# Second layer norm emitted chunk by chunk inside the output projection, with the buffers of y2 and of the projection's result exchanged

## The chip, the cores and the metric

The kernel runs on the 8 cores of one Trainium2 chip. Each core computes 1024 of the 8192 tokens; every core reads all the weights, and no core waits for another. The metric is the device time in microseconds (us) of the slowest core. TensorE is called PE in the profile, VectorE DVE, ScalarE ACT, GpSimd POOL and SyncE SP.

## The reference

Input x has 4 x 2048 tokens of width D = 2048. The attention part has 16 heads of 128 columns; the FFN is 8192 wide.

```python
q, v = x @ Wq, x @ Wv
new = lam * prev + vt                        # scan over tokens, per head
y = q * states
y = (y - mu) * rsqrt(var + 1e-5) * ln_g + ln_b
y = y * silu(x @ Wg)
x = layernorm(x + y @ Wo)                    # the second layer norm
h = silu(x @ gate_w.T) * (x @ up_w.T)
x = layernorm(x + h @ w_down.T)
```

## The kernel before, in words

The program is written engine by engine. Each `@blk.tensor`, `@blk.vector` and so on appends instructions to that engine's queue, in the order in which the Python code emits them, and an engine executes its queue in that order. Counting semaphores (`tick`, `wait_ge`) join the engines, and the table `mil` keeps the count that an event has. There is no scheduler.

A core's 1024 tokens are NCH = 8 chunks of 128. SBUF holds four large bf16 buffers of 128 partitions: `tbuf` (the transposed activations that the matmuls read), `bbuf`, `qbuf` and `vbuf`. PSUM has seven banks `p[0]` to `p[6]` and `ptr`; transposes go to `ptr` and `p[6]` in turn (`tp_bank`). `wtb` lets PE wait until a bank's last reader is done.

The stages in order are: load and transpose x; projections q, v and the gates g (a silu of each gate goes to `bbuf`), with the scan beside g; the first layer norm's statistics (L690 to L770); y2; the output projection; the second layer norm; the FFN; the last layer norm.

y2 (L772 to L804) is normalization, scale and shift, and the product with the gate, four DVE operations on 128x512 (L788, L790, L792, L797), first for all 16 tiles of the first 512 tokens, then for the second. It reads y from `qbuf` and the gate from `bbuf`, and L797 writes into `bbuf`.

The output projection (L841 to L900) multiplies y2 by Wo, whose 8 panels of 256 columns come in two halves of four, as only four fit. For each half, for each chunk ci, for each panel pl there is a group of 16 matmuls of 128x256 into a bank from `wo_banks`, and DVE evicts it with a CAST (L889). Groups take the banks in turn. The matmul of step k waits for the y2 tile k. The panels of the second half are loaded as the last chunk's groups of the first half are done with each slot (L857). Behind the last panel of a chunk in the second half, `emit_ln2A(ci)` puts into DVE's queue L826, which adds x (loaded by SP into `sscr`, two slots in turn) and sums the rows, and L835, which sums the squares.

The second layer norm stands behind the whole projection, as two loops over the chunks. The first (L902 to L937) makes mean and variance of a chunk out of small DVE operations of 128x1 (L908 to L917), a square root on ACT (L924) and the reciprocal on DVE (L930, L934). The second (L940 to L989) normalizes the chunk on DVE (L946), transposes it on PE in two groups of eight (L971), and copies it on DVE to `tbuf` (L986). The FFN's first matmul (L1047) waits for the last of these copies, `x2T_done`. POOL issues its first weights when the projection's matmuls are done (L1007).

Of the kernel before, what the change touches and what calls it, by code (L numbers as in the profile page):

```python
# [38 lines left out]
def build_program(c: Cfg):  # L39
# [92 lines left out]
    def dwait(eng_obj, key):  # L132
        name, v = key
        eng_obj.wait_ge(ds[name][0], v)
# [14 lines left out]
    mil = {}  # L149
# [131 lines left out]
    @blk.vector  # L281
    def _(v):
        v.wait_ge(sV, mil["llbc"])
        v.wait_ge(sP, mil["ident"])
        for h in range(H):
            v.tensor_scalar_mul(sscr[:, h * 128:(h + 1) * 128],
                                tscr[:, 0:128], llbc[:, h:h + 1])
            inst = v.tensor_scalar_mul(sscr[:, 2048 + h * 128:2048 + (h + 1) * 128],
                                       tscr[:, 128:256], llbc[:, h:h + 1])
        mil["dmul_all"] = tick(inst, "V")  # L290

# [10 lines left out]
    @blk.scalar  # L302
    def _(sc):
        sc.wait_ge(sP, mil["dmask_all"])
        for h in range(H):
            sc.activation(decay[:, h * 128:(h + 1) * 128],
                          sscr[:, h * 128:(h + 1) * 128], AF.Exp)
            inst = sc.activation(wpow[:, h * 128:(h + 1) * 128],
                                 sscr[:, 2048 + h * 128:2048 + (h + 1) * 128],
                                 AF.Exp)  # L310
        mil["decay_done"] = tick(inst, "S")

# [17 lines left out]
    @blk.scalar  # L330
    def _(sc):
        sc.wait_ge(sV, mil["rmul_all"])
        for st in range(NCH):
            inst = sc.activation(sscr[:, 2048 + st * H:2048 + (st + 1) * H],
                                 sscr[:, st * H:(st + 1) * H], AF.Exp)
        mil["rexp_all"] = tick(inst, "S")

    @blk.vector
    def _(v):
        v.wait_ge(sS, mil["rexp_all"])  # L340
        for st in range(NCH):
            inst = v.tensor_scalar_mul(wredT[:, st * H:(st + 1) * H],
                                       sscr[:, 2048 + st * H:2048 + (st + 1) * H],
                                       llbc[:, H:H + 1])
        mil["wred_done"] = tick(inst, "V")

# [426 lines left out]
    for n2 in range(NN2):  # L773
        for pi in range(NPAN):
            for dtl in range(NDT):
                dt = pi * NDT + dtl
                ggrp = pi * NDT * NN2 + dtl * NN2 + n2

                @blk.vector
                def _(v, dt=dt, n2=n2, ggrp=ggrp):  # L780
                    if first_y2[0]:
                        first_y2[0] = False
                        v.wait_ge(sT, mil["l1bc_done"])
                    v.wait_ge(sS, mil[("gsil", ggrp)])
# [12 lines left out]
                    inst = v.tensor_mul(gsl, tmp, gsl)  # L797
                    mil[("y2", ggrp)] = tick(inst, "V")
                if n2 == NN2 - 1:
                    mil[("y2dt", dt)] = cnt["V"]  # L800
        mil[("y2h", n2)] = cnt["V"]
# [4 lines left out]
    def emit_ln2A(ci):  # L806
# [14 lines left out]
        @blk.vector  # L821
        def _(v, ci=ci, xsl=xsl, mc=mc):
            dwait(v, mil[("xld", ci)])
            v.wait_ge(sV, mil[("attn_ci", ci)])
            rsl = qbuf[:, ci * D:(ci + 1) * D]
            inst = v.scalar_tensor_tensor(rsl, rsl, 1.0, sscr[:, xsl:xsl + D],  # L826
                                          ALU.mult, ALU.add,
                                          accum_out=mscr[:, mc:mc + 1])
            mil[("l2res", ci)] = tick(inst, "V")

        @blk.vector
        def _(v, ci=ci, mc=mc):
            v.wait_ge(sV, cnt["V"])
            rsl = qbuf[:, ci * D:(ci + 1) * D]
            inst = v.scalar_tensor_tensor(sqscr[:, 0:D], rsl, 1.0, rsl,  # L835
                                          ALU.mult, ALU.mult,
                                          accum_out=mscr[:, mc + 1:mc + 2])
            mil[("l2sq", ci)] = tick(inst, "V")


    wo_banks = [4, 5, 6]  # L841
    ogrp = 0
    PH = min(4, NPAN)
    NHALF = NPAN // PH
    for pl in range(PH):
        @blk.gpsimd
        def _(g, pl=pl):
            if pl == 0:
                g.wait_ge(sT, mil[("gpdone", NPAN - 1)])
            mil[("wop", pl)] = panel_dma(g, "o", pl, pl)  # L850

    for half in range(NHALF):
        if half >= 1:
            for pl in range(PH):
                @blk.gpsimd
                def _(g, half=half, pl=pl):
                    g.wait_ge(sT, mil[("wo_slot_free", half - 1, pl)])  # L857
                    mil[("wop", half * PH + pl)] = panel_dma(
                        g, "o", half * PH + pl, pl)
        for ci in range(NCH):  # L860
            n2c = ci // (NCH // NN2)
            for pl in range(PH):
                pi = half * PH + pl
                bk = wo_banks[ogrp % 3]

                @blk.tensor
                def _(t, half=half, ci=ci, pl=pl, pi=pi, bk=bk, n2c=n2c,
                      ogrp=ogrp):
                    if ci == 0:
                        dwait(t, mil[("wop", pi)])  # L870
                    wtb(t, bk)
                    for k in range(KT):
                        gk = (k // NDT) * NDT * NN2 + (k % NDT) * NN2 + n2c
                        t.wait_ge(sV, mil[("y2", gk)])
                        inst = t.matmul(  # L875
                            p[bk][:, 0:PW],
                            bbuf[:, k * TOK + ci * 128: k * TOK + (ci + 1) * 128],
                            warena[:, pl * WSL + k * PW: pl * WSL + (k + 1) * PW],
                            start=(k == 0), stop=(k == KT - 1))
                    mil[("omm", ogrp)] = tick(inst, "T")  # L880
                    bank_w[bk] = ("T", cnt["T"])
                    if ci == NCH - 1:
                        mil[("wo_slot_free", half, pl)] = cnt["T"]

                @blk.vector
                def _(v, ci=ci, pi=pi, bk=bk, ogrp=ogrp):
                    v.wait_ge(sT, mil[("omm", ogrp)])
                    v.wait_ge(sV, mil[("y2dt", ((ci + 1) * D - 1) // TOK)])
                    tick(v.tensor_copy(  # L889
                        qbuf[:, ci * D + pi * PW: ci * D + (pi + 1) * PW],  # L890
                        p[bk][:, 0:PW]), "V")
                    mil[("oev", ogrp)] = cnt["V"]
                    bank_r[bk] = ("V", cnt["V"])
                    if pi == NPAN - 1:
                        mil[("attn_ci", ci)] = cnt["V"]
                ogrp += 1
                if pi == NPAN - 1:
                    emit_ln2A(ci)
    mil[("opdone", NPAN - 1)] = cnt["T"]
    mil["attn_done"] = cnt["V"]  # L900

    for ci in range(NCH):  # L902
        mc = ci * 8

        @blk.vector
# [22 lines left out]
        def _(v, ci=ci, mc=mc):  # L928
# [11 lines left out]
    for ci in range(NCH):  # L940
# [12 lines left out]
        for g2 in range(ntg):  # L953
# [24 lines left out]
            def _(v, ci=ci, g2=g2, gpar=gpar):  # L978
# [3 lines left out]
                for j in range(8):  # L982
                    dt = g2 * 8 + j
                    if dt >= KT:
# [2 lines left out]
                        tbuf[:, dt * TOK + ci * 128: dt * TOK + (ci + 1) * 128],  # L987
                        bank[:, j * 128:(j + 1) * 128])
                mil[("l2tev", ci * ntg + g2)] = tick(inst, "V")  # L989
    mil["x2T_done"] = cnt["V"]  # L990
    bank_r[6] = ("V", mil["x2T_done"])
    bank_r[7] = ("V", mil["x2T_done"])
# [360 lines left out]
```

## Time and profile before

| | us |
|---|---|
| median of 2 runs | 2266.5 (2265.37 to 2267.63) |
| the profiled execution, own time | 2267.9 |
| span of its slowest core, core 6 | 2266.4 |
| spans of all cores | 2251.4 to 2266.4 |
| PE busy in it | 1917.9 (85%) |
| DVE busy | 577.6 (25%) |
| ACT busy | 343.1 (15%) |

The span goes from a core's first instruction to its last. Times in the trace are counted from the span's start. A busy PE is a modelled figure, as matmuls overlap; idle time in brackets behind a row of the timeline is that of its engine ahead of the row, with what ended it.

### The profile page before, as it was taken

To read this page: it belongs to the slowest core of one execution; us is meant where nothing else is said; L and a number is where in the kernel's file an instruction comes from. 1 tells how busy PE (TensorE), PEld (TensorE's weight loads), DVE (VectorE), ACT (ScalarE), POOL (GpSimd) and SP (SyncE) were. 2 spreads that over 40 slices of the span, in tenths; PEclk is the share of its full clock that TensorE was granted. 3 is DMA by queue.
4 is the path that set the end of the run, shared out by engine and by line. 5 is a ranking of instruction groups with operands and counts; after the bars stand their busy time and mean duration, and the time that the engine had idled before them with its cause. 6 is when DMAs were issued, how large, how long until landed. Compare 5 with 4: busy or idle time off the path is not lost.

```text
span 2266.4 us, 25392 instructions; the slowest of 8 cores (2251.4 to 2266.4 us)
## 1 busy us (share of the span) xinstructions
PE 1917.9 (85%) x9898; PEld 964.8 (43%) x9898; DVE 577.6 (25%) x1351; ACT 343.1 (15%) x402; POOL 110.1 (5%) x230
## 2 busy tenths in 40 slices
PE   4898999931679299999999999999999999996640
PEld 2346864400456244444444444444444444442210
DVE  4212234578416511001111111111011011111064
ACT  0100014400000222222111211211211211200002
POOL 1000000000000000000000000000000000000000
PEclk9999999965889599999999999999999999998775
DMA  7751334330043224446444443543543543422303
GB/s 119 123 93 26 69 57 75 65 84 0 1 79 109 37 51 80 75 79 108 75 74 75 78 80 66 93 75 57 93 75 56 94 78 62 84 38 47 65 0 148
DMA packets 32453, 161.04 MB, mean 71 GB/s; under 512 B 3668, under 2 KB 3668, under 8 KB 22100
## 3 DMA queue, kind: packets, MB, share of 16 engines
q0 software_dynamic: 29744, 142.62, 36.1%
q1 hardware_dynamic: 2596, 16.79, 2.0%
q8 instruction: 85, 1.39, 0.2%
q14 instruction: 28, 0.23, 0.0%
HBM read 293.62 MB, written 8.39 MB: 133 GB/s over the span
## 4 chain that ended last, share of the span: by engine, by line
PE 81%; DVE 9%; DMA 5%; issue 2%; ACT 2%; DVEq 0%; POOL 0%; ACTq 0%; POOLq 0%; SPq 0%
PE p L1047 20%; PE p L1141 20%; PE p L1078 20%; PE p L875 6%; PE p L492 5%; PE p L590 5%; PE p L370 4%; DMA warena<-wd_t 2%; DMA bbuf<-x_loc 2%; DMA warena<-wo 1%; DVE sqscr L790 1%; DVE sqscr L788 1%; DVE bbuf L797 1%; DVE sqscr L792 1%; DVE mscr L1196 1%
## 5 line engine op out<-in xcount | busy, mean ns | idle before, releaser
L1047 PE MATMUL p<-tbuf,warena 128*128 128x512 bf16 x2048 | 464.7, 380 | 1.7 <-DVE tbuf L986 1.7
L1078 PE MATMUL p<-tbuf,warena 128*128 128x512 bf16 x2048 | 462.9, 379 | 0.0
L1065 ACT ACT_TABLE_LOAD x128 | 164.2, 1283 | 1009.4 <-PE p L1047 1009.4
L1047 PEld LDWEIGHTS p<-tbuf,warena 128*128 128x128 bf16 x2048 | 200.7, 98 | 244.8 <-issue 4.7
L1078 PEld LDWEIGHTS p<-tbuf,warena 128*128 128x128 bf16 x2048 | 200.4, 98 | 241.6
L1141 PE MATMUL p<-warena,vbuf 128*128 128x512 bf16 x1024 | 233.9, 392 | 39.0 <-DMA warena<-wd_t 37.9
L875 PE MATMUL p<-warena,bbuf 128*128 128x256 bf16 x1024 | 150.5, 286 | 100.0 <-DVE bbuf L797 43.6
L1141 PE MATMUL p<-warena,qbuf 128*128 128x512 bf16 x1024 | 222.3, 379 | 0.0
L1157 DVE TENSOR_TENSOR bbuf<-bbuf,p 128x512 bf16<-128x512 bf16 x128 | 88.1, 688 | 404.3 <-PE p L1141 404.3
L1141 PEld LDWEIGHTS p<-warena,vbuf 128*128 128x128 bf16 x1024 | 102.0, 100 | 170.2 <-issue 56.7
L875 PEld LDWEIGHTS p<-warena,bbuf 128*128 128x128 bf16 x1024 | 103.0, 101 | 148.9 <-issue 109.0
L1141 PEld LDWEIGHTS p<-warena,qbuf 128*128 128x128 bf16 x1024 | 100.2, 98 | 120.8
L1098 DVE TENSOR_TENSOR qbuf<-sscr,p 128x512 bf16<-128x512 f32 x64 | 44.0, 687 | 401.7 <-PE p L1078 401.7
L1098 DVE TENSOR_TENSOR vbuf<-sscr,p 128x512 bf16<-128x512 f32 x64 | 44.0, 687 | 398.3 <-PE p L1078 398.3
L370 PE MATMUL p<-tbuf,warena 128*128 128x512 bf16 x512 | 114.2, 387 | 10.6 <-DVE qbuf L384 8.9
L590 PE MATMUL p<-tbuf,warena 128*128 128x512 bf16 x512 | 114.8, 383 | 0.0
L492 PE MATMUL p<-warena,tbuf 128*128 128x256 bf16 x1024 | 113.6, 273 | 0.0
L1007 POOL DMA_DIRECT2D warena<-wgu_t x128 | 67.6, 533 | 944.2 <-PE p L1078 853.7
L492 PEld LDWEIGHTS p<-warena,tbuf 128*128 128x128 bf16 x1024 | 99.8, 98 | 13.6 <-issue 2.0
L606 ACT ACT_TABLE_LOAD x32 | 41.1, 1283 | 311.0 <-PE p L590 311.0
L370 PEld LDWEIGHTS p<-tbuf,warena 128*128 128x128 bf16 x512 | 50.8, 100 | 73.8 <-issue 15.7
L1065 ACT ACTIVATE sscr<-p 128x512 f32<-128x512 f32 x128 | 76.4, 597 | 1.4
(125 smaller groups left out, 730.7 us busy)
## 6 DMA issues: line engine op xcount, KB each, us to landing
warena<-wgu_t POOLq DMA_DIRECT2D x128, 512.0 KB, 8.1
warena<-wd_t POOLq DMA_DIRECT2D x32, 1024.0 KB, 14.9
warena<-wq POOLq DMA_DIRECT2D x8, 1024.0 KB, 9.8
warena<-wv POOLq DMA_DIRECT2D x8, 1024.0 KB, 10.0
warena<-wg POOLq DMA_DIRECT2D x8, 1024.0 KB, 9.9
warena<-wo POOLq DMA_DIRECT2D x8, 1024.0 KB, 18.0
sscr<-x_loc SPq DMA_DIRECT2D x8, 1024.0 KB, 4.9
out_loc<-sscr SPq DMA_DIRECT2D x8, 1024.0 KB, 4.5
```

The costliest lines, as they stand in the source:

```text
L370: inst = t.matmul(p[bk][:, 0:NT], warena[:, slot * WSL + k * PW + dtl * 128: slot * WSL + k * PW + (dtl + 1) * 128], tbuf[:, k * TOK + n2 ...
L492: inst = t.matmul(p[bk][:, 0:PW], tbuf[:, k * TOK + ci * 128: k * TOK + (ci + 1) * 128], warena[:, slot * WSL + k * PW: slot * WSL + (k + ...
L590: inst = t.matmul(p[bk][:, 0:NT], warena[:, slot * WSL + k * PW + dtl * 128: slot * WSL + k * PW + (dtl + 1) * 128], tbuf[:, k * TOK + n2 ...
L606: inst = sc.activation(bbuf[:, dt * TOK + n2 * NT: dt * TOK + (n2 + 1) * NT], p[bk][:, 0:NT], AF.Silu)
L875: inst = t.matmul(p[bk][:, 0:PW], bbuf[:, k * TOK + ci * 128: k * TOK + (ci + 1) * 128], warena[:, pl * WSL + k * PW: pl * WSL + (k + 1) * ...
L1007: return dtick(g.dma_start(AP(warena, slot * GUSL, [[WARENA, 128], [1, GUSL]]), AP(wgu_t.tensor, pj * 128 * GUSL, [[GUSL, 128], [1, GUSL]] ...
L1047: inst = t.matmul(p[gbk][:, 0:NT], warena[:, (j % 2) * GUSL + k * OPW + ot * 128: (j % 2) * GUSL + k * OPW + (ot + 1) * 128], tbuf[:, k * ...
L1065: inst = sc.activation(sscr[:, SIL_OFF + (gg % 2) * NT: SIL_OFF + (gg % 2 + 1) * NT], p[gbk][:, 0:NT], AF.Silu)
L1078: inst = t.matmul(p[ubk][:, 0:NT], warena[:, (2 + j % 2) * GUSL + k * OPW + ot * 128: (2 + j % 2) * GUSL + k * OPW + (ot + 1) * 128], tbuf ...
L1098: inst = v.tensor_mul(buf[:, off + ot * TOK + n2 * NT: off + ot * TOK + (n2 + 1) * NT], sscr[:, SIL_OFF + (gg % 2) * NT: SIL_OFF + (gg % 2 ...
L1141: inst = t.matmul(p[bk][:, 0:512], buf[:, off + ot * TOK + ci * 128: off + ot * TOK + (ci + 1) * 128], warena[:, WD_OFF + sub * WDSL + klo ...
L1157: inst = v.tensor_add(asl, asl, p[bk][:, 0:512])
```

## The change

Four things are changed.

1. y2's last product goes to `qbuf` (in place of y) and not to `bbuf`. The projection's matmuls read it there, and its CASTs, the residual and the squares write and read `bbuf`. The normalization is then in place in `bbuf`.
2. `wo_banks` is `[4, 5]` where it was `[4, 5, 6]`, as `p[6]` is used by the transposes in the same stage.
3. The two loops of the second layer norm become functions, `emit_ln2B(ci)` and `emit_ln2C(ci)`. In the second half of the projection, behind `emit_ln2A(ci)`, both are emitted for chunk ci - 1. For the last chunk they stand behind the loop.
4. The offset 2048 in `sscr` is written `SFREE // 2`. SFREE is 4096, so it is the same number.

```diff
                     gsl = bbuf[:, dt * TOK + n2 * NT: dt * TOK + (n2 + 1) * NT]
-                    inst = v.tensor_mul(gsl, tmp, gsl)
+                    inst = v.tensor_mul(ysl, tmp, gsl)
...
-            rsl = qbuf[:, ci * D:(ci + 1) * D]
+            rsl = bbuf[:, ci * D:(ci + 1) * D]
...
-    wo_banks = [4, 5, 6]
...
-    for ci in range(NCH):
+    def emit_ln2B(ci):
         mc = ci * 8
...
-    for ci in range(NCH):
+
+    def emit_ln2C(ci):
         mc = ci * 8
...
-                                   qbuf[:, ci * D:(ci + 1) * D],
+                                   bbuf[:, ci * D:(ci + 1) * D],
...
+    wo_banks = [4, 5]
...
+                            qbuf[:, k * TOK + ci * 128: k * TOK + (ci + 1) * 128],
...
+                        bbuf[:, ci * D + pi * PW: ci * D + (pi + 1) * PW],
...
+                if pi == NPAN - 1:
+                    emit_ln2A(ci)
+                    if ci >= 1:
+                        emit_ln2B(ci - 1)
+                        emit_ln2C(ci - 1)
+    emit_ln2B(NCH - 1)
+    emit_ln2C(NCH - 1)
```

PE's queue in the second half of the projection, before. Each row with x16 is one group; p4, p5 and p6 are its banks.

```order
L866 UNCONDITIONAL_BRANCH
L875 MATMUL p4<-warena,bbuf 128x256 [waits sV] x16
L866 UNCONDITIONAL_BRANCH
L875 MATMUL p5<-warena,bbuf 128x256 [waits sV] x16
L866 UNCONDITIONAL_BRANCH
L875 MATMUL p6<-warena,bbuf 128x256 [waits sV] x16
```

The groups of all chunks follow each other, and no transpose stands among them.

PE's queue in the same stage now, from the last two groups of one chunk to the first two of the next. L966 is the projection's matmul and L912 the transpose.

```order
L966 MATMUL p4<-warena,qbuf 128x256 [waits sV] x16
L957 UNCONDITIONAL_BRANCH
L966 MATMUL p5<-warena,qbuf 128x256 [waits sV] x16
L897 UNCONDITIONAL_BRANCH
L912 MATMUL ptr<-ident,bbuf 128x128 [waits sV]
L912 MATMUL ptr<-ident,bbuf 128x128 x7
L897 UNCONDITIONAL_BRANCH
L912 MATMUL p6<-ident,bbuf 128x128 [waits sV]
L912 MATMUL p6<-ident,bbuf 128x128 x7
L957 UNCONDITIONAL_BRANCH
L966 MATMUL p4<-warena,qbuf 128x256 [waits sV] x16
L957 UNCONDITIONAL_BRANCH
```

The transposes of the chunk before stand between two chunks' groups, with a wait for DVE at their head, and the groups use two banks.

DVE's queue behind the last CAST of chunk 1 in the second half, before. L826 and L835 are the residual and the squares.

```order
L889 CAST qbuf<-p4 128x256 [waits sT,sV]
L821 UNCONDITIONAL_BRANCH
L826 SCALAR_TENSOR_TENSOR qbuf,mscr<-qbuf,sscr 128x2048 [waits d_xld1,sV]
L831 UNCONDITIONAL_BRANCH
L835 SCALAR_TENSOR_TENSOR sqscr,mscr<-qbuf 128x2048 [waits sV]
L885 UNCONDITIONAL_BRANCH
L889 CAST qbuf<-p5 128x256 [waits sT,sV]
```

And now, in the same place. L856 is the variance, L869 and L873 follow ACT's square root, L887 is the normalization and L927 the copy out of the transposes.

```order
L835 SCALAR_TENSOR_TENSOR sqscr,mscr<-bbuf 128x2048 [waits sV]
L844 UNCONDITIONAL_BRANCH
L847 TENSOR_SCALAR mscr<-mscr 128x1 [waits sV]
L849 TENSOR_SCALAR mscr<-mscr 128x1
L852 TENSOR_TENSOR mscr<-mscr 128x1 [waits sV]
L856 TENSOR_TENSOR mscr<-mscr 128x1 [waits sV]
L866 UNCONDITIONAL_BRANCH
L869 RECIPROCAL mscr<-mscr 128x1 [waits sS]
L873 SCALAR_TENSOR_TENSOR mscr<-mscr 128x1 [waits sV]
L884 UNCONDITIONAL_BRANCH
L887 TENSOR_SCALAR bbuf<-bbuf,mscr 128x2048 [waits sV]
L918 UNCONDITIONAL_BRANCH
```

The statistics, the normalization and the copies of chunk 0 stand behind the squares of chunk 1 and ahead of the CASTs of chunk 2.

## Rows read from the trace of the kernel before

**Rows 1.** All cores: span, granted clock of TensorE.
```profile
core 6: 2266.4 us, clock 0.923
...
die 0 (median of its cores): 2260.7 us, clock 0.924
```
**Rows 2.** The page: busy tenths in 40 slices of 56.7 us.
```profile
PE   4898999931679299999999999999999999996640
...
DVE  4212234578416511001111111111011011111064
```
**Rows 3.** Windows: stretch, its length, busy time of each engine, PEclk, DMA share, GB/s.
```profile
672.00:727.00 55.00, 54.94 (x399) 38.99 (x399) 36.71 (x48) 0.00 (x0) 0.00 (x0) 0.97 0.33 116
...
736.00:799.00 63.00, 15.06 (x130) 13.02 (x128) 34.68 (x189) 12.62 (x16) 2.12 (x4) 0.52 0.20 34
```
**Rows 4.** Timeline of DVE: start us, length us, what; the first evictions.
```profile
583.48 1.08 DVE L889 CAST qbuf<-p 128x256 bf16<-128x256 f32 x3
587.89 0.42 DVE L889 CAST qbuf<-p 128x256 bf16<-128x256 f32 x1 [3.34 <-PE p L875]
589.85 0.42 DVE L889 CAST qbuf<-p 128x256 bf16<-128x256 f32 x1 [1.54 <-PE p L875]
...
593.34 0.42 DVE L889 CAST qbuf<-p 128x256 bf16<-128x256 f32 x1 [1.32 <-PE p L875]
```
**Rows 5.** Chain that ended last, projection: start, length, what.
```profile
584.14 10.14 PE p L875 x74
...
691.58 35.37 PE p L875 x256
```
**Rows 6.** Timeline, second half, CASTs of chunk 1: first two, and the last.
```profile
680.11 0.75 DVE L889 CAST qbuf<-p 128x256 bf16<-128x256 f32 x2
...
683.28 0.42 DVE L889 CAST qbuf<-p 128x256 bf16<-128x256 f32 x1 [1.62 <-PE p L875]
```
**Rows 7.** Timeline, from the last matmuls and the last CAST of chunk 7.
```profile
727.82 8.32 PE L875 MATMUL p<-warena,bbuf 128*128 128x256 bf16 x60
...
736.32 0.42 DVE L889 CAST qbuf<-p 128x256 bf16<-128x256 f32 x1 [1.74 <-PE p L875]
...
736.84 2.29 DVE L826 SCALAR_TENSOR_TENSOR qbuf<-qbuf,sscr 128x2048 bf16<-128x2048 bf16 x1
...
741.47 0.15 DVE L908 TENSOR_SCALAR mscr<-mscr 128x1 f32<-128x1 f32 x1
```
**Rows 8.** Timeline, statistics of the last chunk, normalization and transposes of the first.
```profile
761.65 0.15 DVE L908 TENSOR_SCALAR mscr<-mscr 128x1 f32<-128x1 f32 x1
...
764.73 0.81 DVE L946 TENSOR_SCALAR bbuf<-qbuf,mscr 128x2048 bf16<-128x2048 bf16 x1
...
765.79 1.01 PE L971 MATMUL ptr<-ident,bbuf 128*128 128x128 bf16 x8 [29.66 <-DVE bbuf L946]
...
766.60 1.06 PE L971 MATMUL p<-ident,bbuf 128*128 128x128 bf16 x8
...
769.02 0.81 DVE L946 TENSOR_SCALAR bbuf<-qbuf,mscr 128x2048 bf16<-128x2048 bf16 x1
```
**Rows 9.** Windows of PE alone: stretch, length, busy (matmuls), PEclk, DMA share, GB/s.
```profile
586.00:588.00 2.00, 2.00 (x12) 0.50 0.00 0
588.00:590.00 2.00, 2.00 (x20) 0.99 0.00 0
...
654.00:656.00 2.00, 2.00 (x10) 0.50 0.98 147
```
**Rows 10.** Timeline, last chunk's normalization and the FFN's first matmuls.
```profile
794.78 0.81 DVE L946 TENSOR_SCALAR bbuf<-qbuf,mscr 128x2048 bf16<-128x2048 bf16 x1
...
799.40 5.41 PE L1047 MATMUL p<-tbuf,warena 128*128 128x512 bf16 x16 [1.70 <-DVE tbuf L986]
```
**Rows 11.** DMA from 736 to 770: GB/s in 40 slices of 0.85 us.
```profile
GB/s 0 0 0 10 135 202 193 116 174 183 164 111 111 212 183 222 231 193 29 0 0 0 0 0 0 0 0 0 0 0 0 0 0 0 10 0 0 0 0 0
```
**Rows 12.** Timeline, a group between the landings of the second half's panels.
```profile
652.61 3.44 PE L875 MATMUL p<-warena,bbuf 128*128 128x256 bf16 x16 [4.34 <-DMA warena<-wo]
```

More of the change, by code:

```diff
@@ L287, in _ @@
                                 tscr[:, 0:128], llbc[:, h:h + 1])
-            inst = v.tensor_scalar_mul(sscr[:, 2048 + h * 128:2048 + (h + 1) * 128],
+            inst = v.tensor_scalar_mul(sscr[:, SFREE // 2 + h * 128:SFREE // 2 + (h + 1) * 128],
                                        tscr[:, 128:256], llbc[:, h:h + 1])
@@ L308, in _ @@
             inst = sc.activation(wpow[:, h * 128:(h + 1) * 128],
-                                 sscr[:, 2048 + h * 128:2048 + (h + 1) * 128],
+                                 sscr[:, SFREE // 2 + h * 128:SFREE // 2 + (h + 1) * 128],
                                  AF.Exp)
@@ L333, in _ @@
         for st in range(NCH):
-            inst = sc.activation(sscr[:, 2048 + st * H:2048 + (st + 1) * H],
+            inst = sc.activation(sscr[:, SFREE // 2 + st * H:SFREE // 2 + (st + 1) * H],
                                  sscr[:, st * H:(st + 1) * H], AF.Exp)
@@ L342, in _ @@
             inst = v.tensor_scalar_mul(wredT[:, st * H:(st + 1) * H],
-                                       sscr[:, 2048 + st * H:2048 + (st + 1) * H],
+                                       sscr[:, SFREE // 2 + st * H:SFREE // 2 + (st + 1) * H],
                                        llbc[:, H:H + 1])
@@ L833, in _ @@
             v.wait_ge(sV, cnt["V"])
-            rsl = qbuf[:, ci * D:(ci + 1) * D]
+            rsl = bbuf[:, ci * D:(ci + 1) * D]
             inst = v.scalar_tensor_tensor(sqscr[:, 0:D], rsl, 1.0, rsl,
@@ L838, in _ @@
             mil[("l2sq", ci)] = tick(inst, "V")
-    wo_banks = [4, 5, 6]
[L842 to L859, printed above, removed]
-        for ci in range(NCH):
[L861 to L898, printed above, removed]
@@ L939, in build_program @@
     ntg = (KT + 7) // 8
-    for ci in range(NCH):
+    def emit_ln2C(ci):
         mc = ci * 8
@@ L989, in _ @@
                 mil[("l2tev", ci * ntg + g2)] = tick(inst, "V")
+    wo_banks = [4, 5]
+    ogrp = 0
+    PH = min(4, NPAN)
+    NHALF = NPAN // PH
+    for pl in range(PH):
+        @blk.gpsimd
+        def _(g, pl=pl):
+            if pl == 0:
+                g.wait_ge(sT, mil[("gpdone", NPAN - 1)])
+            mil[("wop", pl)] = panel_dma(g, "o", pl, pl)
+    for half in range(NHALF):
+        if half >= 1:
+            for pl in range(PH):
+                @blk.gpsimd
+                def _(g, half=half, pl=pl):
+                    g.wait_ge(sT, mil[("wo_slot_free", half - 1, pl)])
+                    mil[("wop", half * PH + pl)] = panel_dma(
+                        g, "o", half * PH + pl, pl)
+        for ci in range(NCH):
+            n2c = ci // (NCH // NN2)
+            for pl in range(PH):
+                pi = half * PH + pl
+                bk = wo_banks[ogrp % len(wo_banks)]
+                @blk.tensor
+                def _(t, half=half, ci=ci, pl=pl, pi=pi, bk=bk, n2c=n2c,
+                      ogrp=ogrp):
+                    if ci == 0:
+                        dwait(t, mil[("wop", pi)])
+                    wtb(t, bk)
+                    for k in range(KT):
+                        gk = (k // NDT) * NDT * NN2 + (k % NDT) * NN2 + n2c
+                        t.wait_ge(sV, mil[("y2", gk)])
+                        inst = t.matmul(
+                            p[bk][:, 0:PW],
+                            qbuf[:, k * TOK + ci * 128: k * TOK + (ci + 1) * 128],
+                            warena[:, pl * WSL + k * PW: pl * WSL + (k + 1) * PW],
+                            start=(k == 0), stop=(k == KT - 1))
+                    mil[("omm", ogrp)] = tick(inst, "T")
+                    bank_w[bk] = ("T", cnt["T"])
+                    if ci == NCH - 1:
+                        mil[("wo_slot_free", half, pl)] = cnt["T"]
+                @blk.vector
+                def _(v, ci=ci, pi=pi, bk=bk, ogrp=ogrp):
+                    v.wait_ge(sT, mil[("omm", ogrp)])
+                    v.wait_ge(sV, mil[("y2dt", ((ci + 1) * D - 1) // TOK)])
+                    tick(v.tensor_copy(
+                        bbuf[:, ci * D + pi * PW: ci * D + (pi + 1) * PW],
+                        p[bk][:, 0:PW]), "V")
+                    mil[("oev", ogrp)] = cnt["V"]
+                    bank_r[bk] = ("V", cnt["V"])
+                    if pi == NPAN - 1:
+                        mil[("attn_ci", ci)] = cnt["V"]
+                ogrp += 1
+                if pi == NPAN - 1:
+                    emit_ln2A(ci)
+                    if ci >= 1:
+                        emit_ln2B(ci - 1)
+                        emit_ln2C(ci - 1)
@@ L990, in build_program @@
+    emit_ln2B(NCH - 1)
+    emit_ln2C(NCH - 1)
+    mil[("opdone", NPAN - 1)] = cnt["T"]
+    mil["attn_done"] = cnt["V"]
     mil["x2T_done"] = cnt["V"]
```

2 lines of the change are left out of this document (removed).

## The prediction

> **What bounds the kernel now.** I read the clock and span of all cores first: core 6 is the slowest at 2266.4 us and its granted clock, 0.923, is that of the others [rows 1], so one core can stand for all. Then the page's slices: TensorE (PE) is nine tenths busy nearly everywhere after slice 14, and the hole in it is in slices 9 to 14 (each is 56.7 us), where VectorE (DVE) is busy four to seven tenths [rows 2]. The stages of that stretch come from the view by windows [rows 3]: the second half of the output projection, once its weights are there, runs PE 54.94 of 55 us, and then 736 to 799 holds 63 us in which PE is busy 15.06 and DVE 34.68. This last stage is the second layer norm: one chunk's statistics after another, then normalization and transposes. What ends it is DVE's chain with its round trips to ScalarE and PE, and the FFN's first matmul waits for it. The change cuts into exactly this stage and into the projection ahead of it; the FFN and what follows it, 1467 us, keeps its instructions and waits. So the sum is made from 584 to 799 us, and the rest of the time is taken over as it is.
>
> **The start of the projection: two PSUM banks for three.** While DVE finishes y2, PE may run ahead of the first eviction by as many groups as there are banks. Before, three evictions stand at once behind the last y2 and PE starts group four 0.66 us after the first of them begins [rows 4]. With banks 4 and 5 alone PE runs ahead by two, and 30 groups of the first half stand behind 583.48 in place of 29. A group costs 2.21 us at the sustained rate (256 matmuls in 35.37 us, times 16) [rows 5], so +2.2 us. The panels of the second half are released by the last groups of the first, and their landing is what PE waits for there, so the delay passes on whole. In steady state a bank has the other bank's 2.21 us to be evicted in and a CAST takes 0.42 us [rows 6]; no wait there. y2 written into qbuf and the projection's result into bbuf are the same operations on the same shapes and types, only the buffer's name differs, so both bounds are what they took before, 0.42 us for a CAST, and nothing is gained or lost.
>
> **Second half, chunk 1.** From chunk 0 on DVE has the residual and the sum of squares (L826, L835) behind each chunk's last CAST. In before the third bank covers them: PE's third group of the next chunk goes on while two CASTs wait until 680.11. Now the third group needs the first of those CASTs: it starts at 680.11 + 0.66 = 680.77, two groups end at 685.2, and the chunk's last CAST is at about 685.4 instead of 683.28 [rows 6]: +2.1 us.
>
> **Chunks 2 to 7, where the price lies.** The new order puts the 16 transposes of chunk ci-1 into PE's queue behind the four groups of chunk ci and ahead of those of chunk ci+1, and they wait for DVE's normalization. PE executes in the order of its queue, so the groups of ci+1, whose data and banks are free, stand behind that wait. DVE has this to do between the last CAST of chunk ci and the release: CAST to L826 0.52, L826 to L908, the squares between them, 4.63 [rows 7]; the statistics chain with its square root on ScalarE, L908 to L946, 3.08; L946 to the first transpose, 1.06 [rows 8]. With 0.18 from the end of the matmuls to the CAST that is 9.5 us in which PE has nothing. L826 and L835 were hidden under the next chunk's matmuls before; in the new order they are on PE's path for each chunk, because the chain for ci-1 is queued on DVE behind the statistics of ci.
>
> Then PE's burst: two times eight transposes, 1.87 us [rows 8], and 64 projection matmuls. PE comes out of 9.5 us of idleness, and the granted clock shows what this means here: 0.50 (1.2 GHz) from 584 to 588 after 43 us of near idleness, 0.99 (2.4 GHz) after that [rows 9]; the first eviction in the same place is 3.75 us behind the start, the second 1.96 behind it, and the next two 3.49 on, 1.74 each [rows 4]. So 64 matmuls out of idleness take 9.0 us, slow start included (the fast groups behind it make up for it: 74 matmuls took 10.14 [rows 5], 137 ns each, the sustained rate). The transposes come ahead and take a share of the slow stretch. Bounds for the burst: 1.87 + 4 x 1.74 = 8.8 us if the clock is up by the first group, and 15.6 us if it never rises (below). I take 1.87 + 8.84 (four groups at the sustained rate) less 0.3 for the share, 10.4 us, nearest to the row at 584. A chunk then costs 9.5 + 10.4 = 19.9 us where it cost (736.32 - 683.28) / 6 = 8.84 [rows 6, 7]. Six times the difference of 11.06 is +66.4 us.
>
> DVE is not late elsewhere: its 16 copies are done 3.2 us after the first transpose (769.02, where the next chunk's L946 begins, against 765.79), before PE has the next group done [rows 8]. The x loads wait for L826 two chunks back and have more time than before.
>
> **The tail.** Before, last CAST to first FFN matmul is 799.40 - 736.32 = 63.1 us. Now only two chunks' work is left: 0.52 + 4.63, then chunk 6 with 3.08 and 4.29 (one L946 to the next), then chunk 7 with 3.08 and 4.62 from L946 to the FFN [rows 7, 8, 10], 20.2 us. That is -42.9 us. The cover of the first FFN weights was 63 us and is now 20; their four transfers, issued behind the last matmuls, moved data until slice 19, some 16 us from 736 [rows 11]. The first panel is one of them, so it costs nothing; a rest of a few us would be lost only if the other cores' loads coincide worse.
>
> **Sum.** 2.2 + 2.1 + 66.4 - 42.9 = +27.8 us. The profiled execution took 2267.9 us (span 2266.4), 1.4 above the median of the two runs, 2266.5. So 2295.7 by its own time, 2294 against the median: slower by 1.2%. In words: 43 us of the normalization leave the stage behind the projection, and six waits of 9.5 us come into it, each holding also the residual and the squares that were hidden.
>
> **Rivals.** First, the cold projection. The groups that ran between waits for panels took 3.44 us for 16 matmuls, at a granted clock of 0.50 for most of it, though only 4.34 us of idleness stood ahead [rows 9, 12], the first of three such groups. If a burst after 9.5 us never gets the full clock, it takes 1.87 + 4 x 3.44 = 15.6 us, a chunk 25.1, and six of them +31 us more: 2325 us, slower by 2.6%. Against it: those groups were single, and at 584 the clock was up 4 us into the work; the burst here has 10 us of it. The Trainium skill (TensorE: Matmul & The Clock Gate, section HAM oscillation) describes exactly this pattern, waits between short bursts by which each burst starts at the reduced clock; by that rule each chunk's first group or two would run at 1.2 GHz, with which the trace agrees (0.50 until 588), and its worst case, no recovery within a burst, gives this rival's 2325 us. Chance 9%.
>
> Second, on the other side: the interleaving hides what it should. Its place is PE's wait ahead of the transposes; if PE were not held by it, DVE would set the pace, a chunk being 0.52 + 4.63 + 3.08 + 4.29 and four CASTs at 0.36 (three in 1.08 [rows 4]), 14.0 us. Then chunk 7's last CAST is at 683.3 + 6 x 14.0 = 767.3, the FFN starts at 787.5, with the 2.2 us from the start 789.7: -9.7 us, 2257. It decides from the point at which PE's idle time per chunk falls below 4.9 us, where 6 x (4.9 + 10.4 - 8.84) is the 38.6 us that the other terms give back. For it speaks the room of DVE, idle a third of the projection's second half [rows 3]; against it the plain order of PE's queue. The Trainium skill (Perfetto Trace Analysis, section Optimization Strategy) says that performance may be improved by interleaving regimes with different busiest engines; by that rule this change should gain, and the traces bear it out only as far as the order leaves PE free to go on. Chance 3%.
>
> Third, the change doing nothing to the schedule is excluded by the order; but the FFN's first weights or the panels of Wo could land otherwise and move the sum by 5 us either way; that is in the range, and what is left, 3%, is for things that I don't see.
>
> **How the numbers follow.** Forecast 85%, cold 9%, hidden 3%, unseen 3%. The forecast's own range: the burst between 8.8 and 11.5 us moves the sum from -10 to +7, 2284 to 2301. Towards the cold rival it is reached further, as a partly cold burst is the likeliest miss: 2282 to 2315. A change of 2% (45 us) is about what a measurement of this kernel can tell from none; 2312 is reached by the cold rival and little else, so slower 0.11, faster 0.01.
>
> **What would show it.** In the changed profile: 799.40 for the first FFN matmul becomes about 827; PE idle ahead of the transposes is seven waits of some 9.5 us, released by the normalization; the last CASTs of chunks are 19 to 21 us apart; DVE's wait for the FFN shrinks to a tail of 20 us; the granted clock is 0.5 in each burst's first 3 to 4 us and near 1 behind. Gaps under 5 us would make the second rival right, groups of 3.4 us to the burst's end the first, and a changed FFN (longer than 1467 us) would mean that I overlooked something behind.

## The result and the profile after

The changed kernel is slower: the ratio of its times to those of the kernel before is 1.0178, with a 95% interval of 1.0131 to 1.0225. Left out here and below are runs in which the cores of one die took over 1% longer at a lower clock (here four of twelve, 2330 to 2663 us). The interval is wide because the rest lie in two groups: five at 2294.0 to 2298.9 us, and three at 2320.7 to 2322.3. The profiled run is of the upper group, and six of its eight cores show a granted clock of 0.81 for some 130 us at the start of the FFN. When the same kernel was run again beside the experiments (below), its runs were at 2295.4 to 2296.8 and the ratio was 1.0116, with an interval of 1.0098 to 1.0134, so I take the lower group for the kernel's time. The forecast was 2294 us, slower by 1.2%, with a range of 2282 to 2315.

In the profiled execution it is seen that the longer time comes with the clock in the FFN. The first view is that of the clock by core, the other two are windows of PE alone on core 0 and on core 4 (stretch, length, busy time, PEclk, DMA share, GB/s).

```profile
core 0: 2320.5 us, clock 0.909
...
core 4: 2285.2 us, clock 0.916
```

```profile
870.00:900.00 30.00, 30.00 (x116) 0.81 0.38 70
930.00:960.00 30.00, 30.00 (x116) 0.81 0.31 54
1000.00:1040.00 40.00, 40.00 (x187) 1.00 0.43 79
```

```profile
870.00:900.00 30.00, 29.84 (x138) 1.00 0.37 70
930.00:960.00 30.00, 29.84 (x138) 1.00 0.47 87
```

Both cores run the same FFN. In 30 us core 0 does 116 matmuls where core 4 does 138, and it ends 35 us later, having started the FFN 6.6 us later (835.00 for 828.42). What brought the low clock this view doesn't tell; e8 below bears on it. Core 4, which is free of it, is read from here on.

In the page of the changed kernel (slices of 58.0 us now) the one low slice of the layer norm has become four half-busy ones: behind the low slices 9 and 10 stand 9, 6, 5, 5 and 7 tenths where the kernel before had 6, 7, 9, 2 and 9 [rows 2].

```profile
PE   4898999810965579999999999999999999997640
```

It is no longer one stretch of 63 us [rows 3] but seven waits and a tail. This is the timeline of PE on core 4 (start us, length us, what, in brackets the idle time ahead and what ended it).

```profile
693.96 1.01 PE L912 MATMUL ptr<-ident,bbuf 128*128 128x128 bf16 x8 [9.43 <-DVE bbuf L887]
694.76 1.06 PE L912 MATMUL p<-ident,bbuf 128*128 128x128 bf16 x8
695.62 8.95 PE L966 MATMUL p<-warena,qbuf 128*128 128x256 bf16 x64
713.99 1.01 PE L912 MATMUL ptr<-ident,bbuf 128*128 128x128 bf16 x8 [9.42 <-DVE bbuf L887]
...
756.21 7.67 PE L966 MATMUL p<-warena,qbuf 128*128 128x256 bf16 x64
...
812.92 1.01 PE L912 MATMUL ptr<-ident,bbuf 128*128 128x128 bf16 x8 [9.43 <-DVE bbuf L887]
...
820.24 1.01 PE L912 MATMUL ptr<-ident,bbuf 128*128 128x128 bf16 x8 [5.45 <-DVE bbuf L887]
...
828.42 1.91 PE L1055 MATMUL p<-tbuf,warena 128*128 128x512 bf16 x4 [6.32 <-DMA warena<-wgu_t]
```

Each chunk's 64 matmuls are followed by 9.43 us of nothing, ended by the normalization (L887), and from the first chunk's transposes to the seventh's it is (812.92 - 693.96) / 6 = 19.83 us per chunk, where it was 8.84 [rows 6, 7]. The last row is what the prediction did not have: the FFN's first matmul waits 6.32 us, and no longer for the last copy [rows 10] but for its weights. DVE's timeline on the same core, in the seventh wait, shows what PE waited for.

```profile
803.66 0.42 DVE L980 CAST bbuf<-p 128x256 bf16<-128x256 f32 x1 [1.32 <-PE p L966]
804.19 2.29 DVE L826 SCALAR_TENSOR_TENSOR bbuf<-bbuf,sscr 128x2048 bf16<-128x2048 bf16 x1
...
806.60 2.29 DVE L835 SCALAR_TENSOR_TENSOR sqscr<-bbuf 128x2048 bf16<-128x2048 bf16 x1
...
811.32 0.16 DVE L869 RECIPROCAL mscr<-mscr 128x1 f32<-128x1 f32 x1 [1.77 <-ACT mscr L863]
...
811.86 0.81 DVE L887 TENSOR_SCALAR bbuf<-bbuf,mscr 128x2048 bf16<-128x2048 bf16 x1
```

Half of the wait is the residual and the squares of the chunk just finished, which the transposes of the chunk ahead don't need. They are only first in the queue.

The granted clock within a burst, from windows of 2 us on core 4 (here with all engines' busy times ahead of PEclk, DMA share and GB/s), goes as it did at 584 in the kernel before [rows 9].

```profile
796.00:798.00 2.00, 2.00 (x12) 1.34 (x10) 0.21 (x2) 0.00 (x0) 0.00 (x0) 0.50 0.00 0
798.00:800.00 2.00, 2.00 (x19) 1.75 (x18) 0.42 (x1) 0.00 (x0) 0.00 (x0) 0.95 0.00 0
```

The burst began at 792.90 at 1.2 GHz and is at 2.4 some 5 us later. The time to the rise differs from burst to burst: in the one that began at 754.55 the clock was up after less than 3 us (windows of PE alone), and its 64 matmuls took 7.67 us where the others took 8.49 to 9.26. It rises within every burst.

```profile
755.00:757.00 2.00, 2.00 (x18) 0.50 0.03 8
757.00:759.00 2.00, 2.00 (x19) 0.94 0.00 0
```

And this is how the FFN's first weights came late: in the timeline of the same core the release stands behind the last transposes, not behind the last projection matmul.

```profile
822.64 2.12 POOL L1015 DMA_DIRECT2D warena<-wgu_t  x4 [172.28 <-PE p L912]
```

The releaser is L912, the transpose. Before, it was L875, the projection.

### The profile page after: what moved, and what is told of

Read it like the earlier page. It is cut to its first block, busy times and chain, and to the rows that moved or that the text cites. A ratio compares the mean times of both kernels' runs of the same rounds, so it can differ in the third digit from the quotient of the medians.

```text
span 2320.7 us, 25392 instructions; the slowest of 8 cores (2285.2 to 2320.7 us)
## 1 busy us (share of the span) xinstructions
PE 1944.1 (84%) x9898; PEld 977.4 (42%) x9898; DVE 579.1 (25%) x1351; ACT 343.0 (15%) x402; POOL 110.1 (5%) x230
## 4 chain that ended last, share of the span: by engine, by line
PE 81%; DVE 9%; DMA 5%; issue 2%; ACT 2%; DVEq 0%; POOL 0%; ACTq 0%; POOLq 0%; SPq 0%
PE p L1055 20%; PE p L1086 20%; PE p L1149 19%; PE p L966 6%; PE p L492 5%; PE p L590 5%; PE p L370 4%; DMA warena<-wd_t 2%; DMA bbuf<-x_loc 1%; DVE sqscr L790 1%; DVE sqscr L788 1%; DVE qbuf L797 1%; DMA warena<-wo 1%; DVE sqscr L792 1%; DVE mscr L1204 1%
## 5 line engine op out<-in xcount | busy, mean ns | idle before, releaser
L1055 PE MATMUL p<-tbuf,warena 128*128 128x512 bf16 x2048 | 476.2, 387 | 6.0 <-DMA warena<-wgu_t 6.0
L1086 PE MATMUL p<-tbuf,warena 128*128 128x512 bf16 x2048 | 475.0, 386 | 0.0
L1055 PEld LDWEIGHTS p<-tbuf,warena 128*128 128x128 bf16 x2048 | 203.3, 99 | 257.7 <-issue 46.4
L1086 PEld LDWEIGHTS p<-tbuf,warena 128*128 128x128 bf16 x2048 | 203.2, 99 | 250.8 <-issue 39.4
L966 PE MATMUL p<-warena,qbuf 128*128 128x256 bf16 x1024 | 151.0, 301 | 103.6 <-DVE bbuf L980 47.6
L966 PEld LDWEIGHTS p<-warena,qbuf 128*128 128x128 bf16 x1024 | 109.3, 107 | 145.7 <-issue 112.1
L1149 PEld LDWEIGHTS p<-warena,qbuf 128*128 128x128 bf16 x1024 | 100.2, 98 | 120.8
L370 PE MATMUL p<-tbuf,warena 128*128 128x512 bf16 x512 | 115.5, 390 | 10.5 <-DVE qbuf L384 9.1
L590 PE MATMUL p<-tbuf,warena 128*128 128x512 bf16 x512 | 114.8, 383 | 0.0
L370 PEld LDWEIGHTS p<-tbuf,warena 128*128 128x128 bf16 x512 | 51.1, 100 | 74.7 <-issue 17.5
```

Of the source, the lines that this page charges most:

```text
L370: inst = t.matmul(p[bk][:, 0:NT], warena[:, slot * WSL + k * PW + dtl * 128: slot * WSL + k * PW + (dtl + 1) * 128], tbuf[:, k * TOK + n2 ...
L590: inst = t.matmul(p[bk][:, 0:NT], warena[:, slot * WSL + k * PW + dtl * 128: slot * WSL + k * PW + (dtl + 1) * 128], tbuf[:, k * TOK + n2 ...
L966: inst = t.matmul(p[bk][:, 0:PW], qbuf[:, k * TOK + ci * 128: k * TOK + (ci + 1) * 128], warena[:, pl * WSL + k * PW: pl * WSL + (k + 1) * ...
L1055: inst = t.matmul(p[gbk][:, 0:NT], warena[:, (j % 2) * GUSL + k * OPW + ot * 128: (j % 2) * GUSL + k * OPW + (ot + 1) * 128], tbuf[:, k * ...
L1086: inst = t.matmul(p[ubk][:, 0:NT], warena[:, (2 + j % 2) * GUSL + k * OPW + ot * 128: (2 + j % 2) * GUSL + k * OPW + (ot + 1) * 128], tbuf ...
L1149: inst = t.matmul(p[bk][:, 0:512], buf[:, off + ot * TOK + ci * 128: off + ot * TOK + (ci + 1) * 128], warena[:, WD_OFF + sub * WDSL + klo ...
```

## The experiments

The theory after the result: (1) PE stands still in the order of its queue for all that DVE has queued ahead of a normalization, 9.43 us per chunk; (2) the tail is shorter by what was moved; (3) the release of the FFN's weights slid behind the transposes. Rivals: the reduced clock of the bursts is the main price; or the two PSUM banks are. All diffs are against the changed kernel unless another is named.

**e1: the release put back.** `opdone` is the count that POOL waits for before it loads the first FFN weights. The change left the line `mil[("opdone", NPAN - 1)] = cnt["T"]` where the loops had been moved ahead of it, so that the count now includes the transposes.

```diff
-    mil[("opdone", NPAN - 1)] = cnt["T"]
+    mil[("opdone", NPAN - 1)] = mil[("omm", ogrp - 1)]
```

> The changed kernel, with the release of the FFN's first weights (L1015) put back to the last projection matmul; in the changed kernel it had slid behind the last transposes. Theory 1 (the release is a term of its own, missed in the prediction): the first FFN matmul no longer waits for its weights, it comes 4 to 6 us sooner on each core, and undisturbed runs fall from 2294 to 2299 us to 2289 to 2294. Rival (the weights were late only because all cores asked for them at once): the wait stays in part, gain below 2 us. If the runs near 2320 us come from the pattern of bursts and idleness in the projection, they come here too.

Measured: 2293.6 to 2294.0 us, ratio 1.0112 (1.0094 to 1.0130). PE's waits on core 4, by what they were for (total us, times, longest):

```profile
PE ptr L912 <- DVE bbuf L887: 71.5, 8, 9.4
PE p L1055 <- DVE tbuf L927: 1.7, 1, 1.7
PE p L966 <- DVE bbuf L980: 1.3, 1, 1.3
```

The wait for weights (6.3 us there in the changed kernel) is gone and the wait for the last copy, 1.7, is back. From the last CAST to the FFN's first matmul the eight cores take 20.2 us in the mean, and 25.5 in the second profile of the changed kernel (e8), so the term is shown, and 5.2 us in size at the place. The mean start of the FFN falls by a little more, from 832.8 us to 826.7, as 0.9 us of that are there at the last CAST already. Of these 6.1 us the cores' spans keep 3.9 in the mean of the profiles, as the part from the FFN's start to the end takes 2.1 us longer (see the part on the hardware). The time of the slowest core is 1 to 3 us below e8's 2295.4 to 2296.8, which is too little for the two intervals to tell apart. So the theory is right at the place, and most of what it expected of the time isn't shown.

**e2: banks and buffers without the interleaving.**

```diff
                 if pi == NPAN - 1:
                     emit_ln2A(ci)
-                    if ci >= 1:
-                        emit_ln2B(ci - 1)
-                        emit_ln2C(ci - 1)
-    emit_ln2B(NCH - 1)
-    emit_ln2C(NCH - 1)
     mil[("opdone", NPAN - 1)] = cnt["T"]
+    for ci in range(NCH):
+        emit_ln2B(ci)
+    for ci in range(NCH):
+        emit_ln2C(ci)
```

> The changed kernel with the two loops of the second layer norm put back behind the projection; two banks and the exchanged buffers stay. Theory 1: two banks cost 2.2 us at the start and 2.1 us in chunk 1 and 0.5 to 2 us per later chunk (the third group waits for the residual and squares there too, which the prediction counted only for chunk 1), 4 to 14 us in all: 2271 to 2281. Rival (buffer exchange costs something): more than 15 us. If the runs near 2320 us come from the bursts, none is seen here.

The line of `opdone` stands ahead of the loops here, so the release is early again, as in the kernel before.

Measured: 2277.3 (the profiled one), 2283.9 and 2284.6 us, ratio 1.0069 (1.0048 to 1.0091). The first lies in the expected range, the others 3 us above it. On core 4 PE waits for evictions in the second half:

```profile
PE p L966 <- DVE bbuf L980: 11.1, 7, 1.7
```

Seven waits of 1.6 us, one for each chunk behind the first: the third group waits for a CAST that stands behind the residual and the squares. The first half shows the other term: 480 matmuls in one stretch of 66.6 us where the kernel before had 464 in 64.1, so 2.5 us for the group that is no longer done ahead. The two banks thus cost about 14 us by themselves, but not in the changed kernel, where all of these waits but chunk 1's lie inside the wait for the normalization. The FFN starts 16.2 us later in the mean of the cores (814.5 for 798.3), of which 1.1 are there already when y2 ends; that leaves 1 or 2 us for everything else, the exchanged buffers among it. The stretch from the last CAST to the FFN is what it was, 63.2 us in the mean of both.

**e3: the normalization ahead of the residual.**

```diff
                 if pi == NPAN - 1:
-                    emit_ln2A(ci)
                     if ci >= 1:
                         emit_ln2B(ci - 1)
                         emit_ln2C(ci - 1)
+                    emit_ln2A(ci)
```

> The changed kernel, with chunk ci-1's statistics, normalization and transposes ahead of chunk ci's residual and squares on DVE. Theory 1 (PE stands still for everything that DVE has queued ahead of the normalization): PE's wait ahead of the transposes falls from 9.43 to about 4.7 us, a part comes back as a wait of the third group for DVE (2 to 3 us), chunks come 17 to 18.5 us apart in place of 19 to 20, 8 to 16 us faster than the changed kernel. Rival (the slow clock of each burst is the main price): wait shorter, chunk distance within 0.5 us of the changed kernel's.

Measured: 2282.7 to 2286.2 us, ratio 1.0069 (1.0051 to 1.0087), some 12 us below e8 in the mean of the runs. PE on core 4, one chunk:

```profile
725.96 0.61 PE L912 MATMUL ptr<-ident,bbuf 128*128 128x128 bf16 x8 [4.62 <-DVE bbuf L887]
...
734.07 4.37 PE L966 MATMUL p<-warena,qbuf 128*128 128x256 bf16 x32 [1.91 <-DVE bbuf L980]
...
743.05 0.62 PE L912 MATMUL ptr<-ident,bbuf 128*128 128x128 bf16 x8 [4.62 <-DVE bbuf L887]
```

The wait falls from 9.43 to 4.62, and 1.91 us come back as the wait for the eviction; 17.1 us per chunk. As the first theory had it. The eight transposes took 0.61 us here and not 1.01: the granted clock was still at its full level after 4.62 us of idleness in several chunks and fell only within the burst, as windows of PE alone on core 4 show.

```profile
725.00:726.00 1.00, 0.04 (x1) 1.00 0.00 0
726.00:727.00 1.00, 1.00 (x15) 0.72 0.07 16
727.00:729.00 2.00, 2.00 (x13) 0.50 0.00 0
729.00:730.00 1.00, 1.00 (x7) 0.57 0.00 0
730.00:732.00 2.00, 2.00 (x20) 1.00 0.00 0
```

Here the low clock lasts about 3 us, and in the bursts of the changed kernel 3 to 6. What of a chunk is not waiting takes 17.1 - 4.62 - 1.91 = 10.6 us, where it takes 10.4 in the changed kernel, so the 2.7 us that a chunk gains come from the waits and not from the clock. This speaks against the clock as the main price.

**e4: the transposes one chunk later.** `emit_ln2C` is cut in two: the normalization, and `emit_ln2T` with transposes and copies.

```diff
                     if ci >= 1:
                         emit_ln2B(ci - 1)
                         emit_ln2C(ci - 1)
+                    if ci >= 2:
+                        emit_ln2T(ci - 2)
+    emit_ln2T(NCH - 2)
     emit_ln2B(NCH - 1)
     emit_ln2C(NCH - 1)
+    emit_ln2T(NCH - 1)
```

> The changed kernel with the transposes one chunk later: behind the groups of chunk ci stand those of chunk ci-2, whose normalization is long done; all other work stays. Theory 1 (the price is PE's order, not the interleaving): the 9.43 us waits vanish, DVE sets the pace with 12.6 to 14 us per chunk, the FFN starts at 785 to 795 us instead of 828 to 835, and the time is 2252 to 2262, below before. Rival (DVE and its round trips cannot be hidden, or the throttled clock takes the gain): 2275 or more.

Measured: 2278.7 to 2282.7 us, ratio 1.0054 (1.0036 to 1.0072). The expectation missed. The waits ahead of the transposes vanished, as expected, but the time did not fall below before; it lies where the rival had it. PE on core 4:

```profile
735.74 5.46 PE L967 MATMUL p<-warena,qbuf 128*128 128x256 bf16 x32 [7.49 <-DVE bbuf L981]
741.04 0.61 PE L913 MATMUL ptr<-ident,bbuf 128*128 128x128 bf16 x8
...
741.93 3.74 PE L967 MATMUL p<-warena,qbuf 128*128 128x256 bf16 x32
753.06 5.33 PE L967 MATMUL p<-warena,qbuf 128*128 128x256 bf16 x32 [7.39 <-DVE bbuf L981]
```

PE now goes on with two groups of the next chunk and then waits 7.4 us for the first bank, because DVE evicts it only behind its whole chain. A chunk takes 17.3 us. I had worked out DVE's load and forgotten that with two banks DVE and PE take turns: DVE works 11 us while PE can do two groups, then PE does the other two while DVE has little to do. So the work can't be hidden here, but the reason is the number of banks and not DVE's load, as e5 shows.

**e5: the same with six banks.**

```diff
-    wo_banks = [4, 5]
+    wo_banks = [4, 5, 0, 1, 2, 3]
```

> The kernel with lagging transposes, and six PSUM banks (4, 5, 0, 1, 2, 3) for the projection's results in place of two; banks 0 to 3 are free there once y2 is done. Theory 1 (with the order mended, what held PE for 7.4 us per chunk is that two banks' evictions are queued behind the layer norm on DVE): the wait vanishes, DVE is busy without a pause and sets 12.4 to 13 us per chunk in place of 17.2, 24 to 32 us faster than with two banks: 2246 to 2257, faster than the kernel before. Rival (DVE's place in the queue, not the banks): chunks stay above 15 us, 2265 or more.

Measured: 2245.2 to 2247.1 us, ratio 0.9896 (0.9878 to 0.9913): faster than the kernel before, and 35 us faster than with two banks, a little more than expected. PE on core 2:

```profile
719.35 0.61 PE L913 MATMUL ptr<-ident,bbuf 128*128 128x128 bf16 x8 [1.75 <-DVE tbuf L928]
...
720.84 8.73 PE L967 MATMUL p<-warena,qbuf 128*128 128x256 bf16 x64
731.35 0.61 PE L913 MATMUL ptr<-ident,bbuf 128*128 128x128 bf16 x8 [1.78 <-DVE tbuf L928]
```

12.0 us per chunk. All 64 matmuls run in one piece, and what PE waits for, 1.8 us, are DVE's copies of the transposes before: DVE sets the pace. Of the 12.0 us it waits only 1.8, for ScalarE's square root.

**e7: six banks in the changed kernel's own order.** The diff is that of e5.

> The changed kernel with six banks for two, its order unchanged. Theory 1 (in the changed kernel the wait of PE ahead of the transposes is what counts, and the banks only cost in chunk 1 of the second half): the waits of 9.43 us stay, chunks stay 18.5 to 20.5 us apart, gain 1 to 4 us. Rival (two banks are the change's price): 10 us or more are gained.

Measured: 2291.4 to 2295.6 us, ratio 1.0108 (1.0090 to 1.0126), 2 us below e8 in the mean of the runs. On core 1:

```profile
PE ptr L912 <- DVE bbuf L887: 71.5, 8, 9.4
```

The same 71.5 us as in e1, and 19.7 us per chunk. Banks alone give 2 us, order alone 15 (e4), both together 50. Either of the two limits holds PE when the other is lifted. The first 480 matmuls still take 66.6 us: the four further banks give nothing at the start of the projection.

**e8: the changed kernel once more.**

> The changed kernel once more, beside the others on one chip. Of its first undisturbed runs five were at 2294 to 2299 us and four at 2320 to 2330. If the upper group belongs to the change (its pattern of bursts brings a clock of 0.81 at the start of the FFN), a third or more of these runs are there again, and few or none of the other kernels' without the pattern. If it was that chip's condition, the runs are at 2293 to 2300.

Measured: 2295.4 to 2296.8 us, ratio 1.0116 (1.0098 to 1.0134), and no run near 2320; none of e1 and e7 either, which have the same bursts, nine runs in all. The kernel before has such a run too: one of its six beside e9 took 2284.9 us where the others took 2265.4 to 2270.1, and its two longest cores had a clock of 0.910 and 0.913, though no trace says in which stage. Nothing ties the upper group to the bursts, though with so few runs a small chance of it cannot be excluded.

**e9: lag, six banks and the early release.** e5 with e1's line.

> Lagging transposes and six banks as in e5, with the release of the FFN's weights at the last projection matmul added, alone. Splits e6. Theory 1: the 8.7 us that PE waits for the weights at the FFN's start shrink to 1.7 to 2.1 us (waiting for the last copies), so 6 to 7 us faster than e5's 2245 to 2247: 2238 to 2241; the remaining 17 to 20 us of e6 are then the squares on ScalarE and the split statistics. Rival: the release gains under 3 us, since the transfer needs its time anyway.

Measured: 2242.7 to 2245.8 us, ratio 0.9879 (0.9830 to 0.9929), the interval wide because of the run of the kernel before at 2284.9. By the times it is 1 to 2 us faster than e5, by the ratios it can't be told from it. The start of the FFN is 4 to 14 us sooner on each core, mean 774.8 for 782.9, and PE's wait there 1.7 to 2.1 us. As in e1 only a part of this is the release: the way from the last CAST to the FFN is 5.4 us shorter in the mean (21.2 for 26.6), the rest is there before. So the theory is right at the place and the rival in the time: the part from the FFN's start to the end is 5.7 us longer (1462.5 for 1456.8).

**e6: squares on ScalarE.** e9, with the squares as an activation, and the statistics in two parts (`emit_ln2B` to the square root, `emit_ln2R` from the reciprocal) so that DVE does the residual in between. The diff is against e9, cut to the lines that matter.

```diff
+            inst = sc.activation(sqscr[:, 0:D], bbuf[:, ci * D:(ci + 1) * D],
+                                 AF.Square,
+                                 accum_out=mscr[:, mc + 1:mc + 2])
...
-                    emit_ln2A(ci)
                     if ci >= 1:
                         emit_ln2B(ci - 1)
+                    emit_ln2A(ci)
+                    if ci >= 1:
+                        emit_ln2R(ci - 1)
                         emit_ln2C(ci - 1)
```

> As with six banks, and: the squares on ScalarE (an activation with accumulation) in place of DVE, the statistics split so that DVE does the residual while ScalarE takes the square root, and the release of the FFN's weights at the last projection matmul. DVE then has some 8 us per chunk and PE 8.8 + 1.1. Theory 1: PE sets the pace with 10 to 11 us per chunk, the FFN starts at 760 to 770 us in place of 795 to 802 in the kernel before, 2228 to 2240 us. Rival (ScalarE's table loads and the round trips hold it): 2250 or more.

Measured: 2218.5 to 2222.3 us, ratio 0.9782 (0.9760 to 0.9803). It beats both kernels, and by more than I expected. PE on core 5:

```profile
704.93 8.42 PE L969 MATMUL p<-warena,qbuf 128*128 128x256 bf16 x64
713.32 0.61 PE L915 MATMUL ptr<-ident,bbuf 128*128 128x128 bf16 x8
...
713.76 0.61 PE L915 MATMUL p<-ident,bbuf 128*128 128x128 bf16 x8
714.21 8.45 PE L969 MATMUL p<-warena,qbuf 128*128 128x256 bf16 x64
```

No wait stands in any row: 9.29 us per chunk, transposes included, where the projection alone took 8.84 in the kernel before. The FFN starts at 753 to 760 us, 18.0 us sooner than in e9 in the mean of the cores. The squares and the split statistics were changed together, so what each of them gives isn't shown.

## Why the prediction was right

Point by point, against core 4 of the first profile and the eight cores of e8:

- **Two banks at the start**, +2.2: 480 matmuls in 66.6 us for 464 in 64.1, +2.5.
- **Chunk 1**, +2.1: a wait of 1.79 us ahead of its third group on core 4. Right. e2 shows that the same wait would stand in each chunk if the interleaving were not there; e7, with six banks, that in the changed kernel it counts once: from the landing of the last panel to the last CAST it takes 2.2 us less (130.5 for 132.6 in the mean of the cores).
- **Wait per chunk**, 9.5: measured 9.43 each time. It is made of the parts named; e3 took the residual and squares out of it and 4.8 us went.
- **Burst**, 10.4: 19.83 - 9.43 = 10.40 us in the mean on core 4, and 19.8 us per chunk for 19.9. The slow start was there each time and the clock recovered each time, so the cold rival fell: it asked for 3.44 us per group, and no burst took more than 9.3 us for its four. The bursts' own lengths, 7.6 to 9.3 us for the 64 matmuls on all cores, spread with the moment at which the clock rose; the forecast took one length for all.
- **Tail**, 20.2: with the release put back (e1) it is 20.2 us in the mean of the cores, right to a tenth. In the changed kernel itself the last CAST on core 4 is at 803.66 and the last copies end at 823.54, but the FFN began only at 828.42. The step that failed is "the first panel is one of them, so it costs nothing": I took the release to be behind the last projection matmul, as the kernel before has it, while the moved line makes it count the transposes. Measured cost at the place: 4.2 to 6.4 us on the single cores (waits of 5.9 to 8.1 us for the weights in e8, of 1.7 or 2.1 for the copies before), 5.2 us in the mean (e1). The order of PE and DVE does not show this; the count that POOL waits for does.
- **The FFN taken over as it is**: it isn't. From its first matmul to the end the eight cores took 1463.4 us in the mean before and 1457.1 in e8, 6.3 us less, and the slowest core 1467.0 before (core 6) and 1457.9 (core 2). Half of it, 3.1 us, is less waiting for the last weights; the rest, and the cause, were not found.

Means over the eight cores: the FFN's start moved from 798.3 to 832.8 us, +34.5; the part behind it by -6.3; together +28.2, and the forecast was +27.8. The 34.5 are 1.0 that was there when y2 ended (583.1 and 584.1; the first profile of the changed kernel has 583.1 too, so this isn't the change's), 2.5 for the banks, 0.9 for a later landing of the last panel, 67.8 from there to the last CAST (132.6 for 64.9, where the forecast had 2.1 + 66.4), -42.9 for the tail and 5.2 for the release. So the total is right partly by luck: some 7 us were missed ahead of the FFN, 5 of them the release, and 6 us the other way behind its start. The mechanism and the main term were right without luck: six chunks are 65.8 us (6 x (19.81 - 8.84), core 2) for the 66.4 forecast.

The hiding rival was right in one thing, that DVE has the room for this work (e5: 12.0 us per chunk), but its point of decision, PE's wait below 4.9 us, is not reached in the changed kernel; in e3 with 4.62 and 1.9 us together it isn't either, and the time stays above before.

## What to carry to other kernels

Before work is interleaved into a busy engine's queue, look at what stands at the head of the waiting instruction: everything that the releasing engine has queued ahead of it is paid by the waiting one, and what was hidden work becomes part of the wait. Give the consumer a lag of one stage, and enough buffers for the other direction, since either alone mostly moved the wait to the other here (e4 and e7 gained 15 and 2 us, both together 50). And when code is moved, search for the counts that were taken "so far" (`cnt["T"]`): they move silently.

## What the runs showed of the hardware

- The clock after idle time: after 9.43 us of idleness each burst started at 0.50 and was near 1 some 3 to 6 us on; the 64 matmuls took 7.6 to 9.3 us, the shortest where the clock rose first, against 8.84 at the full clock in the kernel before. So the slow start costs up to 1.6 us between one burst and another, and next to nothing against the steady stream, because that stream isn't at its fastest either: it takes 2.21 us per group, 138 ns per matmul [rows 5], while the groups right behind a slow start are 1.74 us apart, 109 ns per matmul [rows 4]. Why they are faster no run shows.
- Starting the FFN sooner by 6 to 8 us in the mean (e1, e9) shortened the cores' spans by 4 and 2. The rows of waits for the last weights show a part of where it goes: core 6 of the kernel before, and core 4 of the changed kernel, from the FFN's start to the end.

```profile
PE p L1141 <- DMA warena<-wd_t: 37.9, 6, 11.1
```

```profile
PE p L1149 <- DMA warena<-wd_t: 31.2, 6, 9.3
```

  PE waits six times for panels of Wd near the end. In the kernel before and in e9 four cores or more take 1463 us or longer from the FFN's start to the end, with 34 to 38 us of this wait; in e5 and e8, where PE waits for weights at the start, all cores have 31 to 35 us of it and 1454 to 1460. It is tempting to put this down to the early release, but e2 has the early release too, with 30 to 33 us of the wait and 1455 to 1459 on every core of its profiled run (whose spans are 4 us shorter in the mean than those of its other two), and e6 is near it, with one core at 1462.6. So the runs don't show the cause; how the eight cores' loads fall against each other is my guess.
- The 128x2048 square with accumulation took 1.91 us on ScalarE, with a table load of 1.28 ahead, where DVE took 2.29. This is core 5 of e6.

```profile
708.07 1.28 ACT L834 ACT_TABLE_LOAD   x1 [0.72 <-DVE mscr L871]
709.36 1.91 ACT L834 ACTIVATE sqscr<-bbuf 128x2048 bf16<-128x2048 bf16 x1
```
